# Attention block on eight cores: variance about a pivot, halved query and key weights, warm-ups with zeros, and GpSimd scaling the next image's input

## The chip, the cores and the metric

One Trainium2 chip, the same program on its 8 cores, each with two of the 16 images. The metric is the device time in microseconds of the slowest core. Engines: TensorE (PE), VectorE (DVE), ScalarE (ACT), GpSimd (POOL), SyncE (SP, which issues most transfers).

## What is computed

```python
def _group_norm(x, scale, bias):                     # 8 groups of 32 channels
    mean = xg.mean(axis=(2, 3, 4), keepdims=True)
    var = xg.var(axis=(2, 3, 4), keepdims=True)
    xg = (xg - mean) * jax.lax.rsqrt(var + EPS)
    return xn * scale[None, :, None, None] + bias[None, :, None, None]
# x: (16, 256, 32, 32); N = 1024 tokens, 8 heads of d = 32
xn = _group_norm(x, gn_scale, gn_bias).reshape(B, Cc, N)
q = jnp.einsum('oc,bcn->bon', wq, xn) + bq[None, :, None]   # k, v alike
attn = jnp.einsum('bhcn,bhcm->bhnm', q, k) * (1.0 / jnp.sqrt(jnp.float32(d)))
attn = jax.nn.softmax(attn, axis=-1)
out = jnp.einsum('bhnm,bhcm->bhcn', attn, v).reshape(B, Cc, N)
out = jnp.einsum('oc,bcn->bon', wo, out) + bo[None, :, None]
return x + out.reshape(B, Cc, H, W)
```

## The kernel before

Channels lie on partitions in two tiles (t), tokens along the free axis in two halves of 512 (h). The four chunks of an image's input, in the order (h, t), are 128x512 each. Weights and activations are split into a high part, rounded to fp32r by ScalarE, and a low part, the difference, made by VectorE; a projection is the sum of high·high, low·high and high·low products (`SPLIT_TERMS`).

An image has four sections (two groups of four heads, two halves of tokens) of eight steps, so 32 steps. In a step TensorE computes four scores products (line 995), ScalarE two exponentials of 128x1024 (line 554), TensorE the eight products with the values (line 1008). The sums of the exponentials are kept by adding tiles: GpSimd adds the first two tiles of a section (line 448, at steps 1, 9, 17 and 25), VectorE the others (line 767, 2048 columns at a time). All other work is strewn among the steps by tables written out by hand, which give step, bank and job: `PROLOGUE` for what runs ahead of the first step, `FIRST_JOBS` and `SECOND_JOBS` for the two images. Jobs are the parts of q and k (line 935, drained by lines 467 and 721), the values (line 836), norms of q and k (lines 961 and 732), sums of exponentials, output projections (line 1067, residuals in line 708), the mean (line 970) and variance (line 973) of the group norm, and the bound.

The bound: the softmax is shifted by a bound on the scores worked out from the norms. `decide` (lines 636 to 662, VectorE) drains it and writes `loose` (line 655). The engines load it (lines 866 to 870 for TensorE) and branch; in group 1 of image 0 this stands between steps 15 and 16, so that no score of step 16 starts before it (`DECISIONS`).

The group norm of image 1 and its input's scaling run inside image 0: statistics (line 585) at steps 1 and 2, the mean at step 3, the variance at step 4, the power −0.5 on GpSimd (line 422) at step 5, gain and offset (lines 596 to 601) at step 6. Each of the four chunks is then rounded by ScalarE (`round_x`, line 493) at steps 11, 13, 16 and 17 (`X_STEPS`), behind its exponentials, and one step later scaled (`scale_x`, line 611) and split (`split_x`, line 620) by VectorE, ahead of the adds of that step. `scaled` has two buffers.

In the prologue TensorE runs fp32 warm-up products of `group_mean` (`warm_up`, line 1016): 4 after the first chunk of x, 3 after the last, 1 after the mean, 2 after the variance, 1 after the power and 2 after the offset. Then come q(0,0) and k(0,0), one after the other. The queue of SP loads x, then wq, wk, wv, wo, 256 KB each (lines 379 to 385); ScalarE's queue loads the second halves of x.

```python
            def gains(b):
                dve.wait_ge(rstd_ready, b + 1)
                nc.vector.tensor_tensor(gn[:, GAIN, :], gn[:, RSTD, :], vec[:, GN_SCALE, :], ALU.mult)\
...
                nc.vector.tensor_tensor(gn[:, TMP, :], gn[:, MEAN, :], gn[:, GAIN, :], ALU.mult).then_inc(gn_link, 1)
...
                nc.vector.tensor_tensor(gn[:, OFFSET, :], vec[:, GN_BIAS, :], gn[:, TMP, :], ALU.subtract)\
```

## Time and profile before

| | |
|---|---|
| time, median of 3 runs | 221.31 us (221.26 to 221.32) |
| the profiled execution | 221.29 us; its slowest core has a span of 219.5 us |
| spans of cores 0 to 7 | 216.7, 219.5, 218.7, 218.4, 217.3, 219.2, 219.5, 219.5 us |
| granted TensorE clock, mean | 0.981 on core 1, 0.997 on core 5, 1.000 on the others |
| busy, share of the span (slowest core) | TensorE 94%, VectorE 78%, ScalarE 75%, GpSimd 27% |
| the chain that ended last | TensorE 48%, VectorE 7%, ScalarE 5% of the span |

The span runs from the first to the last instruction of a core; the profiled execution's time is 1.8 us more. Shares are means over stages that differ, so stretches and single instructions are read for what bounds each. "Granted clock 1.00" is 2.4 GHz, 0.50 is 1.2 GHz. An entry in brackets behind an instruction is the idle time of its engine ahead of it and what ended that. A count behind a TensorE row is of passes: an fp32 product counts twice.

### The profile page before, as it was taken

The numbers are of one execution on the slowest core, as the hardware profiler recorded it, in microseconds if no ns is written. First come the engines' busy times: TensorE is split into PE (matmuls) and PEld (weight loads), VectorE is DVE, ScalarE is ACT, GpSimd is POOL, SyncE is SP. The second block draws the span as 40 slices with busy tenths as digits, with TensorE's granted clock in tenths as the row PEclk, the third lists the DMA queues.
The fourth block names the chain that finished last, engine by engine and source line by source line (L and its number), as shares of the span: only waits on it lengthen the run. The fifth ranks groups of instructions, "written<-read, shape, count | busy, mean of one in ns | idle before, by whom it ended". The sixth has DMA issues, their size and how long they took to land.

```text
span 219.5 us, 3350 instructions; the slowest of 8 cores (216.7 to 219.5 us)
## 1 busy us (share of the span) xinstructions
PE 206.3 (94%) x1234; PEld 108.7 (50%) x1234; DVE 170.3 (78%) x217; ACT 165.5 (75%) x182; POOL 58.2 (27%) x30
## 2 busy tenths in 40 slices
PE   2799999999998999989999999999999999999991
PEld 2577866555323535546655455554554334345340
DVE  2586554898799999993999399988997599298662
ACT  2256596999899779986888879995779599676700
POOL 8517744130800080005200260008000800440000
PEclk9999999999999999999999999999999999999999
DMA  7924550333400032323000043330020200000022
GB/s 140 342 97 174 213 191 3 143 145 136 153 1 0 3 143 96 145 83 113 0 4 0 0 148 143 145 143 3 0 99 35 61 3 1 0 0 3 32 63 96
DMA packets 10260, 18.12 MB, mean 83 GB/s; under 512 B 1280, under 2 KB 2304, under 8 KB 10240
## 3 DMA queue, kind: packets, MB, share of 16 engines
q1 hardware_dynamic: 9808, 17.33, 22.6%
q10 hardware_dynamic: 432, 0.53, 0.7%
q8 instruction: 12, 0.20, 0.4%
q14 instruction: 8, 0.07, 0.1%
HBM read 3.18 MB, written 2.10 MB: 24 GB/s over the span
## 4 chain that ended last, share of the span: by engine, by line
PE 48%; DVE 7%; ACT 5%; issue 5%; DVEq 0%; ACTq 0%
PE st L995 17%; PE po L1008 15%; PE pj L836 6%; ACT probs L554 5%; PE pj L901 3%; PE pj L935 3%; DVE acc_v L767 2%; DVE xl L620 1%; PE po L901 1%; PE pj L1067 1%; DVE scaled L611 1%; DVE part_l L721 1%; DVE scratch L685 1%; DVE xs L708 0%; PE pj L995 0%
## 5 line engine op out<-in xcount | busy, mean ns | idle before, releaser
L554 ACT ACTIVATE probs<-st,neg_bound 128x1024 f32<-128x1024 f32 x124 | 131.8, 1117 | 27.1 <-PE st L995 24.2
L767 DVE TENSOR_TENSOR acc_v<-acc_v,probs 128x2048 f32<-128x2048 f32 x34 | 77.8, 2288 | 2.9 <-ACT probs L554 1.1
L995 PE MATMUL st<-qs,ks 128*128 128x512 f32 x244 | 75.6, 422 | 1.6 <-ACT probs L554 1.3
L448 POOL TENSOR_TENSOR acc_g<-probs 128x1024 f32<-128x1024 f32 x16 | 38.3, 2417 | 118.3 <-ACT probs L554 118.3
L1008 PE MATMUL po<-probs,v 128*32 128x512 f32 x512 | 63.4, 600 | 0.0
L995 PEld LDWEIGHTS st<-qs,ks 128*128 128x128 f32 x244 | 40.2, 188 | 41.5 <-ACT probs L554 30.5
L1008 PEld LDWEIGHTS po<-probs,v 128*32 128x32 f32 x512 | 12.5, 108 | 29.0 <-issue 27.5
L767 DVE TENSOR_TENSOR acc_v<-acc_g,probs 128x2048 f32<-128x2048 f32 x8 | 18.3, 2284 | 2.9 <-POOL acc_g L448 2.9
L721 DVE SCALAR_TENSOR_TENSOR part_l<-pj,vec,part_h 128x512 fp32r<-128x512 f32 x12 | 9.0, 746 | 7.3 <-ACT part_h L467 7.3
L685 DVE STREAM_TRANSPOSE scratch<-pj 128x512 f32<-128x512 f32 x7 | 5.0, 713 | 11.5 <-PE pj L901 11.5
L1016 PE MATMUL st<-group_mean 128*128 128x128 f32 x26 | 7.6, 455 | 5.7 <-DMA xs<-x 5.4
L585 DVE BATCH_NORM_STATS2 bn<-xs 128x6 f32<-128x512 f32 x8 | 5.0, 682 | 6.2 <-DMA xs<-x 4.8
L1016 PEld LDWEIGHTS st<-group_mean 128*128 128x128 f32 x26 | 6.1, 326 | 6.4 <-issue 4.2
L493 ACT ACTIVATE xh<-xs,gn 128x512 fp32r<-128x512 f32 x8 | 6.2, 815 | 3.6 <-DVE gn L601 3.6
L467 ACT ACTIVATE part_h<-pj,vec 128x512 fp32r<-128x512 f32 x12 | 8.3, 689 | 0.8 <-PE pj L935 0.8
L417 POOL MEMSET ks<- 128x4096 f32 x2 | 7.0, 3514 | 5.2 <-DVE xl L620 5.2
L483 ACT ACTIVATE squares<-part_h 128x512 bf16<-128x512 f32 x13 | 8.4, 646 | 0.0
L620 DVE TENSOR_TENSOR xl<-scaled,xh 128x512 fp32r<-128x512 f32 x8 | 7.6, 961 | 0.1
L708 DVE SCALAR_TENSOR_TENSOR xs<-pj,out_bias,xs 128x512 f32<-128x512 f32 x8 | 5.8, 745 | 2.1 <-PE pj L836 1.3
L901 PE MATMUL pj<-acc_v,ones 128*32 128x512 f32 x56 | 7.4, 599 | 0.0
L417 POOL MEMSET qs<- 128x4096 f32 x2 | 7.0, 3516 | 0.1
L506 ACT ACTIVATE v<-pj 128x512 f32<-128x512 f32 x8 | 4.8, 602 | 2.5 <-PE pj L836 2.5
(147 smaller groups left out, 208.5 us busy)
## 6 DMA issues: line engine op xcount, KB each, us to landing
qs<-part_h SPq DMA_DIRECT2D x16, 256.0 KB, 2.5
ks<-part_h SPq DMA_DIRECT2D x12, 256.0 KB, 2.5
qs<-part_l SPq DMA_DIRECT2D x8, 256.0 KB, 2.5
ks<-part_l SPq DMA_DIRECT2D x6, 256.0 KB, 2.5
out<-xs SPq DMA_DIRECT2D x3, 512.0 KB, 4.3
xs<-x SPq DMA_DIRECT2D x1, 1024.0 KB, 7.5
ks<-oh SPq DMA_DIRECT2D x4, 256.0 KB, 2.5
xs<-x SPq DMA_DIRECT2D x2, 256.0 KB, 4.6
```

Source lines behind the costliest of these rows:

```text
L417: nc.gpsimd.memset(rows[:, g, :, :].bitcast(F32), value).then_inc(rows_set, 1)
L448: nc.gpsimd.tensor_tensor(acc_g[:, hs, :], probs[:, (T - 1) % RING, hs, :], probs[:, T % RING, hs, :], ALU.add).then_inc(added_g, 1)
L483: nc.scalar.activation(squares[:, n % 2, :], high[:, HALF * h:HALF * h + HALF].bitcast(F32), ACT.Square).then_inc(squared, 1)
L554: nc.scalar.activation(probs[:, T % RING, 2 * h:2 * h + 2, :], score_pairs[pair_of_scores(2 * T + h)], ACT.Exp, bias=neg_bound[:, g:g + 1] ...
L620: nc.vector.tensor_tensor(xl[:, t, hs], scaled[:, i % 2, :], xh[:, t, hs].bitcast(F32), ALU.subtract).then_inc(x_split, 1)
L721: nc.vector.scalar_tensor_tensor(out=low[:, hs], in0=bank[:, :], scalar=vec[:, BQ + int(kind == "k"), g:g + 1], in1=high[:, hs].bitcast(F3 ...
L767: nc.vector.tensor_tensor(acc_v[:, :, :], before[:, :, :], probs[:, T % RING, :, :], ALU.add).then_inc(added_v, 1)
L836: ins = nc.tensor.matmul(bank, lhs(a, t), rhs(c, t), start=i == 0, stop=i == len(terms) - 1)
L901: ins = nc.tensor.matmul(bank[D * j:D * j + D, :], ones[:, :], tile[:, j, :], start=start, stop=stop)
L995: ins = nc.tensor.matmul(score_pairs[pair_of_scores(k)][:, j, :], ks[:, g, 2 * e + j, P * m:P * m + P], qs[:, g, 2 * e + j, HALF * h:HALF ...
L1008: ins = nc.tensor.matmul(po[S % 2][D * j:D * j + D, :], v[:, T // STEPS % 2, m, P * g + D * j:P * g + D * j + D], probs[:, T % RING, j, :] ...
L1016: nc.tensor.matmul(st[0][:, 0, 0:P], group_mean[:, :], group_mean[:, :], start=True, stop=True)
```

## The change

1. *Variance about a pivot.* The mean job is now a product of `group_mean` with the means of the two first halves, and waits for three of the four statistics, which are taken in the order t0h0, t0h1, t1h0, t1h1. The variance job is four fp32 products (eight passes): the group mean of the deviations from that pivot, the spread with eps, and the negative mean of the deviations. VAR takes two small operations in place of one; DEV and TMP are made ahead of the power, so that OFFSET (one operation per tile) and GAIN follow it directly.
2. *Halved weights.* wq and wk are loaded, rounded and split by columns of 128, in the order q0, k0, v, q1, k1, o. The second halves are rounded and split at the end of the prologue. The splits of q0 and k0 stand behind the variance's drain.
3. *Warm-ups.* 128x256 products in bf16 of the zeroed tile `squares` in place of fp32 products of `group_mean`: 14 after the first chunk of x (none after the last), 4 after the mean, 9 after the variance, 3 after the power, 5 after the offset.
4. `first_products` interleaves the twelve products of q(0,0) and k(0,0), starting with those of the first chunk.
5. *Jobs.* The bias goes from the prologue to step 1, v(2) from step 1 to the prologue, sums 2 from step 18 to 17, and tile 18 is added at its usual place.
6. *GpSimd.* Behind its adds at step 9 it makes `xh` and `scaled` of chunks 0 and 1 and `scaled` of chunks 2 and 3 (line 454 of the changed kernel), the last two each waiting for the split two chunks earlier. ScalarE rounds chunks 2 and 3 alone, at steps 15 and 17. VectorE's four scalings of image 1 are gone, its splits are at steps 13, 15, 16 and 18.
7. *Tail.* The last output products of tile 0 are finished before those of tile 1 begin.

GpSimd's order, around step 9 of image 0 (`acc_g` is its sum of two tiles, `gn` the power). Before:

```order
L448 TENSOR_TENSOR acc_g<-probs 128x1024 x2
L422 TENSOR_TENSOR gn<-gn 128x2
L448 TENSOR_TENSOR acc_g<-probs 128x1024 x14
```

And of the change:

```order
L490 TENSOR_TENSOR acc_g<-probs 128x1024 x2
L446 TENSOR_TENSOR gn<-gn 128x2
L490 TENSOR_TENSOR acc_g<-probs 128x1024 x2
L454 TENSOR_SCALAR xh<-xs,gn 128x512
L454 TENSOR_SCALAR scaled<-xs,gn 128x512
L454 TENSOR_SCALAR xh<-xs,gn 128x512
L454 TENSOR_SCALAR scaled<-xs,gn 128x512 x3
L490 TENSOR_TENSOR acc_g<-probs 128x1024 x12
```

Six instructions came in between the adds of step 9 and those of step 17.

VectorE's order from the reduction of a part's norms at step 10 to `head_largest`, with which the decision begins (`xl` is a split of the next image's x, `acc_v` an add). Before:

```order
L732 TENSOR_REDUCE norms<-pj 128x1
L767 TENSOR_TENSOR acc_v<-acc_g,probs 128x2048
L732 TENSOR_REDUCE norms<-pj 128x1
L631 TENSOR_TENSOR by_head<-head_sb,norms 128x64
L611 TENSOR_SCALAR scaled<-xs,gn 128x512
L620 TENSOR_TENSOR xl<-scaled,xh 128x512
L767 TENSOR_TENSOR acc_v<-acc_v,probs 128x2048 x2
L640 TENSOR_REDUCE head_largest<-pj 128x8
```

And of the change:

```order
L788 TENSOR_REDUCE norms<-pj 128x1
L833 TENSOR_TENSOR acc_v<-acc_g,probs 128x2048
L788 TENSOR_REDUCE norms<-pj 128x1
L687 TENSOR_TENSOR by_head<-head_sb,norms 128x64
L833 TENSOR_TENSOR acc_v<-acc_v,probs 128x2048
L675 TENSOR_TENSOR xl<-scaled,xh 128x512
L833 TENSOR_TENSOR acc_v<-acc_v,probs 128x2048
L696 TENSOR_REDUCE head_largest<-pj 128x8
```

The scaling is gone and the split stands one add later.

The diff, cut to its core:

```diff
@@ -76,21 +76,20 @@
     (6, ("mean",)), (7, ("var",)), (0, ("q", 0, 0, 1)), (1, ("k", 0, 0, 1)), (4, ("k", 1, 0, 1)),
     (2, ("norm", "q", 0, 0, 1)), (5, ("q", 1, 0, 1)), (3, ("norm", "k", 0, 0, 1)), (2, ("norm", "k", 1, 0, 1)),
     (3, ("norm", "q", 1, 0, 1)), (6, ("v", 0, 1)), (7, ("bound", 0, 1)), (7, ("v", 1, 1)),
-    (6, ("bias",)),
+    (6, ("v", 2, 1)),
 ]
 
 PROLOGUE_DRAINS = [
     ("mean",), ("var",), ("q", 0, 0, 1), ("k", 0, 0, 1), ("norm", "q", 0, 0, 1), ("norm", "k", 0, 0, 1),
     ("norm", "k", 1, 0, 1), ("norm", "q", 1, 0, 1), ("bound", 0, 1), ("k", 1, 0, 1), ("q", 1, 0, 1),
-    ("bias",),
 ]
 
 FIRST_JOBS = [
-    (1, 6, ("v", 2, 0)), (2, 7, ("v", 3, 0)), (3, 6, ("q", 0, 1, 0)),
+    (1, 7, ("bias",)), (2, 7, ("v", 3, 0)), (3, 6, ("q", 0, 1, 0)),
...
     (7, 6, ("k", 0, 1, 0)), (8, 7, ("norm", "k", 1, 1, 0)), (9, 6, ("q", 1, 1, 0)), (9, 7, ("sums", 1)),
     (10, 7, ("norm", "k", 0, 1, 0)), (11, 7, ("norm", "q", 1, 1, 0)), (13, 7, ("bound", 1, 0)),
-    (17, 6, ("q", 0, 0, 1)), (18, 7, ("sums", 2)), (19, 6, ("k", 1, 0, 1)), (20, 7, ("norm", "q", 0, 0, 1)),
+    (17, 6, ("q", 0, 0, 1)), (17, 7, ("sums", 2)), (19, 6, ("k", 1, 0, 1)), (20, 7, ("norm", "q", 0, 0, 1)),
     (21, 6, ("k", 0, 0, 1)), (22, 7, ("norm", "k", 1, 0, 1)), (23, 6, ("q", 1, 0, 1)),
     (24, 7, ("norm", "k", 0, 0, 1)), (25, 6, ("v", 0, 1)), (25, 7, ("sums", 3)), (26, 7, ("norm", "q", 1, 0, 1)),
...
@@ -109,13 +108,20 @@
 RUNS_OF_LAST_PAIRS = {(B - 1, STEPS - 6): True, (B - 1, STEPS - 2): False}
 
 
-LATE_TILES = (18,)
-
-
-STATS_STEPS, AGGREGATE_STEP, RSTD_STEP, GAINS_STEP, X_STEPS = (1, 1, 2, 2), 3, 5, 6, (11, 13, 16, 17)
-
-
-BOUND_LINKS = 5
+LATE_TILES = ()
+
+
+STATS_STEPS, AGGREGATE_STEP, RSTD_STEP, GAINS_STEP, X_STEPS = (1, 1, 2, 2), 3, 5, 6, (None, None, 15, 17)
+
+X_READY_STEP, GPS_ROUNDED = 9, (0, 1)
+
+X_SPLIT_STEPS = (13, 15, 16, 18)
...
+
+            def scale_x(b, i, out, signal):
+
+                h, t = CHUNKS[i]
+                hs = slice(HALF * h, HALF * h + HALF)
+                pool.wait_ge(gain_ready, b + 1)
+                pool.wait_ge(offset_ready, CT * b + t + 1)
+                nc.gpsimd.tensor_scalar(out, xs[:, b, t, hs], gn[:, GAIN, t:t + 1], gn[:, OFFSET, t:t + 1],
+                                        ALU.mult, ALU.add).then_inc(signal, 1)
+
+            def ready_x(b, i):
+
+                h, t = CHUNKS[i]
+                if i in GPS_ROUNDED:
+                    pool.wait_ge(job_filled, BODIES[b - 1].number(("q", 1, 1, 0)))
+                    scale_x(b, i, xh[:, t, HALF * h:HALF * h + HALF], gps_rounded)
+                pool.wait_ge(x_split, len(CHUNKS) * b + i - 1)
+                scale_x(b, i, scaled[:, i % 2, :], x_scaled)
 
             nc.gpsimd.memset(gn[:, POWER, :], -0.5).then_inc(gps_constants, 1)
             nc.gpsimd.memset(ident[:, :], 0.0).then_inc(gps_constants, 1)
...
                     if s == RSTD_STEP and not bd.last:
-                        rstd(bd.drained(("var",)))
+                        rstd(bd.b + 1)
 
         @block.scalar
...
-                nc.vector.tensor_tensor(gn[:, GAIN, :], gn[:, RSTD, :], vec[:, GN_SCALE, :], ALU.mult)\
-                    .then_inc(gn_link, 1)
-                dve.wait_ge(gn_link, 1 + (CT + 3) * b + CT + 2)
-                nc.vector.tensor_tensor(gn[:, TMP, :], gn[:, MEAN, :], gn[:, GAIN, :], ALU.mult).then_inc(gn_link, 1)
-                dve.wait_ge(gn_link, 1 + (CT + 3) * (b + 1))
-                nc.vector.tensor_tensor(gn[:, OFFSET, :], vec[:, GN_BIAS, :], gn[:, TMP, :], ALU.subtract)\
-                    .then_inc(offset_ready, 1)
+                dve.wait_ge(gn_link, 1 + GN_LINKS * (b + 1))
+                for t in range(CT):
+                    nc.vector.scalar_tensor_tensor(out=gn[:, OFFSET, t:t + 1], in0=gn[:, TMP, t:t + 1],
+                                                   scalar=gn[:, RSTD, t:t + 1], in1=vec[:, GN_BIAS, t:t + 1],
+                                                   op0=ALU.mult, op1=ALU.add).then_inc(offset_ready, 1)
+                    if t == 0:
+                        nc.vector.tensor_tensor(gn[:, GAIN, :], gn[:, RSTD, :], vec[:, GN_SCALE, :], ALU.mult)\
+                            .then_inc(gain_ready, 1)
 
             def scale_x(b, i):
 
                 h, t = CHUNKS[i]
                 hs = slice(HALF * h, HALF * h + HALF)
-                dve.wait_ge(offset_ready, b + 1)
-                if len(CHUNKS) * b + i >= 2:
-                    dve.wait_ge(x_split, len(CHUNKS) * b + i - 1)
+                dve.wait_ge(gain_ready, b + 1)
+                dve.wait_ge(offset_ready, CT * b + t + 1)
+                if i >= 2:
+                    dve.wait_ge(x_split, i - 1)
                 nc.vector.tensor_scalar(scaled[:, i % 2, :], xs[:, b, t, hs], gn[:, GAIN, t:t + 1],
                                         gn[:, OFFSET, t:t + 1], ALU.mult, ALU.add).then_inc(x_scaled, 1)
...
                 elif job[0] == "mean":
+                    dve.wait_ge(gn_link, 1 + GN_LINKS * (bd.b + 1) + CT)
                     nc.vector.tensor_tensor(gn[:, DEV, :], mv[:, :, 0], bank[:, 0:CT], ALU.subtract).then_inc(gn_link, 1)
-                    dve.wait_ge(gn_link, 1 + (CT + 3) * (bd.b + 1) + CT + 1)
+                    dve.wait_ge(gn_link, 1 + GN_LINKS * (bd.b + 1) + CT + 1)
                     for t in range(CT):
                         deviation_t = gn[:, DEV, t:t + 1]
...
                 elif job[0] == "var":
-                    nc.vector.tensor_scalar(gn[:, VAR, :], bank[:, 0:CT], EPS, None, ALU.add).then_inc(job_drained, 1)
+                    for t in range(CT):
+                        nc.vector.tensor_scalar(gn[:, VAR, t:t + 1], bank[:, t:t + 1], bank[:, 2 * CT + t:2 * CT + t + 1],
+                                                bank[:, CT + t:CT + t + 1], ALU.mult, ALU.add).then_inc(var_ready, 1)
+                    dve.wait_ge(job_drained, bd.drained(("mean",)))
+                    nc.vector.tensor_tensor(gn[:, DEV, :], bank[:, 2 * CT:3 * CT], gn[:, MEAN, :], ALU.subtract)\
...
-                        if s - 1 in X_STEPS:
-                            scale_x(bd.b + 1, X_STEPS.index(s - 1))
-                            split_x(bd.b + 1, X_STEPS.index(s - 1))
+                        for i in range(len(CHUNKS)):
+                            if s == X_SPLIT_STEPS[i]:
+                                split_x(bd.b + 1, i)
                     if s > 0 and (T - 1) % MB in vector_tiles((T - 1) // MB) and T - 1 not in LATE_TILES:
...
                 return ins
+
+            def first_products(p):
...
+                done = {}
...
+                for i in range(2):
+                    product(i, 0, 0, 0)
+                    product(i, 1, 0, 0)
+                product(0, 0, 0, 1)
+                product(0, 1, 0, 1)
+                product(0, 0, 1, 0)
+                product(1, 0, 0, 1)
+                product(0, 0, 1, 1).then_inc(job_filled, 1)
+                product(1, 1, 0, 1)
+                product(1, 0, 1, 0)
+                product(1, 0, 1, 1).then_inc(job_filled, 1)
 
...
                 elif job[0] == "mean":
-                    pe.wait_ge(gn_link, 1 + (CT + 3) * (bd.b + 1) + CT)
-                    ins = nc.tensor.matmul(bank[:, 0:CT], group_mean[:, :], mv[:, :, 0], start=True, stop=True)
+                    pe.wait_ge(stats_link, len(CHUNKS) * (bd.b + 2) - 1)
+                    ins = nc.tensor.matmul(bank[:, 0:CT], group_mean[:, :], bn[:, :, 0, 1], start=True, stop=True)
                 elif job[0] == "var":
                     pe.wait_ge(spread_ready, CT * (bd.b + 2))
-                    ins = nc.tensor.matmul(bank[:, 0:CT], group_mean[:, :], gn[:, SPREAD, :], start=True, stop=True)
+                    pe.wait_ge(constants, 3 + P // D)
+                    nc.tensor.matmul(bank[:, 0:CT], group_mean[:, :], gn[:, DEV, :], start=True, stop=True)
+                    nc.tensor.matmul(bank[:, CT:2 * CT], group_mean[:, :], gn[:, SPREAD, :], start=True, stop=False)
+                    nc.tensor.matmul(bank[:, CT:2 * CT], group_mean[:, :], eps[:, :], start=False, stop=True)
+                    ins = nc.tensor.matmul(bank[:, 2 * CT:3 * CT], minus_group_mean[:, :], gn[:, DEV, :],
+                                           start=True, stop=True)
                 elif job[0] == "bias":
...
 
                 for i in range(products):
-                    nc.tensor.matmul(st[0][:, 0, 0:P], group_mean[:, :], group_mean[:, :], start=True, stop=True)
-
+                    nc.tensor.matmul(st[0][:, 0, 0:HALF // 2], squares[:, 0, 0:P], squares[:, 0, 0:HALF // 2],
+                                     start=True, stop=True)
+
+            pe.wait_ge(zeros_set, 1)
+            pe.wait_ge(x_first[0][0], 16)
+            warm_up(14)
             pe.wait_ge(constants, 1 + P // D)
-            pe.wait_ge(x_first[0][0], 16)
-            warm_up(4)
-            pe.wait_ge(x_first[CT - 1][NH - 1], 16)
-            warm_up(3)
...
                 if job == ("mean",):
-                    warm_up(1)
+                    warm_up(4)
                 elif job == ("var",):
-                    warm_up(2)
+                    warm_up(9)
                     pe.wait_ge(rstd_ready, 1)
-                    warm_up(1)
+                    warm_up(3)
                     pe.wait_ge(offset_ready, 1)
-                    warm_up(2)
+                    warm_up(5)
             row_maxima(0, 0, len(PROLOGUE_DRAINS), 1)
 
...
@@ -1082,8 +1189,7 @@
             pe.wait_ge(o_rounded, ALL_SECTIONS)
             for t in range(CT):
                 out_terms(pj[t][:, :], t, 1, hs, SPLIT_TERMS[:2])
-            pe.wait_ge(o_split, ALL_SECTIONS)
-            for t in range(CT):
+                pe.wait_ge(o_split, ALL_SECTIONS)
                 out_terms(pj[t][:, :], t, 1, hs, SPLIT_TERMS[2:]).then_inc(job_filled, 1)
 
 
```

## Rows read from the trace of the kernel before

**Rows 1.** Windows, core 7: busy (instructions) per engine, granted TensorE clock, DMA share, GB/s.

```profile
core 7 of [0, 1, 2, 3, 4, 5, 6, 7], span 219.5 us
28.20:56.90 28.70, 28.43 (x175) 16.68 (x174) 20.50 (x28) 25.03 (x31) 9.91 (x5) 1.00 0.33 120
56.90:69.00 12.10, 11.79 (x70) 3.99 (x68) 11.76 (x15) 12.10 (x13) 2.38 (x2) 1.00 0.18 66
71.00:94.60 23.60, 22.37 (x138) 11.17 (x138) 23.15 (x21) 20.48 (x25) 5.19 (x2) 1.00 0.24 90
94.60:172.00 77.40, 77.39 (x490) 41.18 (x490) 63.30 (x69) 63.01 (x67) 16.12 (x7) 1.00 0.19 69
```

**Rows 2.** Timeline, VectorE ahead of the decision: start, busy us, instruction [idle before <-releaser].

```profile
60.39 0.28 DVE L732 TENSOR_REDUCE norms<-pj 128x1 f32<-128x128 f32 x1
60.59 2.28 DVE L767 TENSOR_TENSOR acc_v<-acc_g,probs 128x2048 f32<-128x2048 f32 x1
...
63.25 0.54 DVE L611 TENSOR_SCALAR scaled<-xs,gn 128x512 f32<-128x512 f32 x1
63.83 0.69 DVE L620 TENSOR_TENSOR xl<-scaled,xh 128x512 fp32r<-128x512 f32 x1
...
69.87 0.14 DVE L655 TENSOR_SCALAR loose<-running 1x1 int32<-1x1 f32 x1
```

**Rows 3.** Timeline, TensorE behind the decision and at the next section; ScalarE ahead of it.

```profile
71.55 1.17 PE L995 MATMUL st<-qs,ks 128*128 128x512 f32 x4 [0.73 <-ACT probs L554]
...
94.61 0.73 PE L935 MATMUL pj<-xh,wqh 128*128 128x512 f32 x2 [0.69 <-DVE part_l L721]
...
61.38 0.82 ACT L493 ACTIVATE xh<-xs,gn 128x512 fp32r<-128x512 f32 x1
```

**Rows 4.** Timeline, GpSimd: a fill of 128x4096 and a subtraction of two 128x512.

```profile
1.57 3.51 POOL L417 MEMSET ks<- 128x4096 f32 x1
...
26.48 1.30 POOL L436 TENSOR_TENSOR wol<-probs,woh 128x512 fp32r<-128x512 f32 x1 [1.61 <-DVE neg_bound L659]
```

**Rows 5.** Timeline, GpSimd's pairs of steps 9 and 17, and VectorE beside the second.

```profile
54.55 4.73 POOL L448 TENSOR_TENSOR acc_g<-probs 128x1024 f32<-128x1024 f32 x2 [8.71 <-ACT probs L554]
76.46 5.19 POOL L448 TENSOR_TENSOR acc_g<-probs 128x1024 f32<-128x1024 f32 x2 [17.18 <-ACT probs L554]
...
76.55 2.86 DVE L620 TENSOR_TENSOR xl<-scaled,xh 128x512 fp32r<-128x512 f32 x1
79.33 0.74 DVE L721 SCALAR_TENSOR_TENSOR part_l<-pj,vec,part_h 128x512 fp32r<-128x512 f32 x1
79.99 1.95 DVE L611 TENSOR_SCALAR scaled<-xs,gn 128x512 f32<-128x512 f32 x1
```

**Rows 6.** Windows, core 1, prologue; columns as in rows 1.

```profile
10.00:13.00 3.00, 1.65 (x10) 1.27 (x10) 1.67 (x9) 1.26 (x2) 0.61 (x1) 1.00 1.03 323
13.20:19.50 6.30, 6.17 (x16) 4.75 (x17) 5.80 (x14) 4.14 (x6) 0.96 (x1) 0.50 0.32 129
```

**Rows 7.** Timeline, TensorE: eight small passes of the bias, two of the variance of image 1.

```profile
27.52 0.95 PE L979 MATMUL pj<-vec,probs 128*128 128x1 f32 x8
...
41.32 0.38 PE L973 MATMUL pj<-gn,group_mean 128*128 128x2 f32 x2
```

**Rows 8.** Prologue, core 7: timelines of VectorE and TensorE, and the exponentials by source line.

```profile
7.17 1.88 DVE L585 BATCH_NORM_STATS2 bn<-xs 128x6 f32<-128x512 f32 x3 [2.38 <-DMA xs<-x]
...
10.04 0.16 DVE L742 TENSOR_TENSOR gn<-mv,pj 128x2 f32<-128x2 f32 x1 [0.68 <-PE pj L970]
...
15.45 1.05 PE L935 MATMUL st<-xh,wql 128*128 128x512 f32 x2
...
19.29 0.63 PE L935 MATMUL po<-xh,wkh 128*128 128x512 f32 x2
...
L554 ACT ACTIVATE probs<-st,neg_bound x124: 1102/1116/1162, 27.2 to 207.9; 128x1024 f32<-128x1024 f32 x124
```

**Rows 9.** Timeline, tail: VectorE's last split and TensorE's last products.

```profile
213.15 0.69 DVE L703 TENSOR_TENSOR xl<-scratch,xh 128x512 fp32r<-128x512 f32 x1
...
214.20 0.63 PE L1067 MATMUL pj<-xl,woh 128*128 128x512 f32 x2
```

124 lines of the change are left out of this document (88 added, 36 removed).

## The prediction

> **What bounds the kernel now.** I read, in this order, the spans of the cores, the busy time by stretch, the timeline of each engine about the decision of image 0, the prologue, and the tail. The slowest core has a span of 219.5 us [rows 1]; the profiled execution took 221.29 us and the median is 221.31, so 1.8 us lie around the span and a change of the span is a change of the time. From 28.2 to 56.9 and from 94.6 to 172 TensorE is busy 28.43 of 28.70 and 77.39 of 77.40 us [rows 1]: there only its work counts. From 56.9 to 69 all three of TensorE, VectorE and ScalarE are full (11.79, 11.76 and 12.10 of 12.10), and from 71 to 94.6 VectorE is (23.15 of 23.60) [rows 1].
>
> Between these lies the decision. After step 15 TensorE may not go on until it knows whether the bound is loose, and VectorE comes to that late: in that stretch its idle time is 0.34 us, and line 655 comes at 69.87 [rows 2]. TensorE sits idle 0.73 us before 71.55 [rows 3]. What makes VectorE later before line 655 makes the program longer, one for one, unless it is given back by 94.6, where TensorE last waits for VectorE (0.69 us, line 721) [rows 3].
>
> **Prices that only bounds give.** The new GpSimd instruction, a tensor_scalar of 128x512, is in no row. GpSimd writes 128x4096 in 3.51 us, one eighth of which, with 0.1 for a start, is 0.54; two inputs of 128x512 took 1.30 [rows 4]. One input lies nearer to the first: I take 0.7, with 0.54 and 1.30 as ends. In a sentence by itself: the Trainium skill (GPSIMD Engine Reference, 4.1 Engine selection) calls a one-input operation there roughly line-rate; by it the price would be at the low end and my sum 0.6 lower.
>
> What such an instruction costs VectorE shows at 76.46. While GpSimd's two adds of a pair ran, VectorE's subtraction of line 620 took 2.86 instead of 0.69 us and its scaling 1.95 instead of 0.54, GpSimd's pair 5.19 instead of 4.73; but line 721, which reads one of its inputs from PSUM, kept its 0.74 [rows 2, 5]. So two streams that both want the port take turns by whole instructions. In a full VectorE each GpSimd instruction of length p delays it by about p − 0.13 (it overlaps the tail of the one it waited for: the subtraction resumed with 0.56 of its 0.69 left).
>
> **The change part by part.**
>
> *GpSimd's part.* GpSimd ends its pair of step 9 at 54.55 + 4.73 = 59.3 [rows 5] and now issues four instructions at once (xh, scaled, xh, scaled), then two that wait for splits. VectorE at that time is in its full stretch: transposes, two-input operations and adds of 2.28 us [rows 2]. Each GpSimd instruction gets in between two of them. The first four cost 4 × (0.7 − 0.13) = 2.28. Two reductions of 0.28 read PSUM and can run beside: −0.5. Line 611 at step 12 is gone: −0.57 with its gap. The fifth instruction starts as soon as split 0 is done, and falls among VectorE's adds before the decision: +0.3, since the sixth waits for split 1, which is behind the decision chain. Sum **+1.5**; with p = 0.54 it is +0.9, with 1.30 +3.9. Both ends delay line 655. The order rows of the two engines show it: all six stand ahead of the next adds of GpSimd, and no VectorE instruction but one scaling has left the place ahead of the decision.
>
> *ScalarE* loses two rounds of about 0.82 [rows 3] ahead of the decision. In a stretch where ScalarE is full that lets TensorE finish step 15 some 1.2 us sooner, but only to wait for the decision: worth nothing to the end. After the decision VectorE loses three scalings (the last is the one of 1.95) and line 620 no longer meets GpSimd's adds at the same place (2.86 against 0.69) [rows 5]: up to 5 us less in the stretch that VectorE bounds. TensorE's own work there is 22.37 of 23.60 [rows 1], so at most 1.2 is to be had, and I count only the 0.69 at 94.6: **−0.7**.
>
> *TensorE's clock.* Idle time before the resumption grows from 0.73 to 0.73 + 1.5 + 1.2, about 3.5 us. In the prologue of core 1 TensorE had a granted clock of 1.00 (2.4 GHz), was idle 1.35 of the 3 us from 10 to 13, and then ran at 0.50 (1.2 GHz) from 13.2 to 19.5, though 6.17 of 6.30 us busy [rows 6]. If the same comes behind the longer idle, 6.3 us at half clock hold 3.1 us less work; part of it lies beside VectorE's limit. Ends 0 and +3.1; I take **+1.7**, the middle, since the only row of a fall speaks for it but is from another stage. The 0.73 idle of before was not followed by a fall (clock 1.00 from 71 to 94.6 [rows 1]).
>
> *Pivot variance, image 1.* Its job at step 4 has eight small passes in place of two; TensorE is full there [rows 1]. Eight passes took 0.95 (line 979), two 0.38 [rows 7]: **+0.6**. The other moves keep the work: bias to step 1 and v(2) into the prologue trade places, 0.95 us against six products of v, in two stretches where TensorE is busy alike. Sums(2) at step 17 instead of 18: nothing.
>
> *Prologue.* Of the terms on the chain to the gains [rows 8]: VectorE's wait for the mean product, 0.68 before line 742, goes, since the mean is taken from three statistics earlier (−0.7). The second statistic takes the chunk from ScalarE's own queue, which need not wait for the second one of SP's; if it has landed, one of the three statistics at 7.17 leaves the chain (−0.6). Six more small passes at half clock: from 0.57 at full clock [rows 7] to twice that, +1.2. One more VAR operation +0.15, one link fewer in the gains −0.2. Sum −0.15, I say **−0.2**. The moved weight splits lie under GpSimd's pow. The halved weights bring q's and k's first halves earlier; TensorE waits for the gains, not for weights, so nothing. Ends: −1.2 when the small passes run at full clock, +0.6 when the queue of warm-ups stands before a product that is ready (nine, three and five of them, in no row). Where the clock rises is part of this: on core 7 a pair of products took 1.05 at 15.45 and 0.63 at 19.29 [rows 8]; 2 us sooner would be worth 0.9, 2 us later as much on the other side.
>
> *Tail.* Tile 0's low product may go once line 703 has ended, at 213.84, where it now goes at 214.20, behind tile 1's high ones [rows 9]: its residual starts 0.36 sooner, and tile 1's follows it on VectorE. Tile 1's last product ends 0.1 later: **−0.25**.
>
> Sum: +1.5 + 1.7 − 0.7 + 0.6 − 0.2 − 0.25 = +2.65, that is 221.3 + 2.65 = 223.95, about **224.0**. By the ends of one cost at a time: p 223.4 to 226.4, the clock 222.3 to 225.4, the prologue 223.0 to 224.8.
>
> **Rivals.**
> - *A, the port does not bind.* GpSimd's instructions fall beside operations with one input in SBUF, or are so short that VectorE loses less than it is given. Then line 655 comes 0.45 sooner (the scaling that left), the idle does not grow to a fall of the clock, and the sum is −0.2 + 0.6 − 0.45 − 0.7 − 0.25 = −1.0: **220.3**, faster; with the prologue at its good end 219.3. For it: line 721 kept its length beside GpSimd [rows 5], and VectorE sheds 5 us in the two stretches. Against it: the 2.86 and 1.95 [rows 5], and that VectorE is full with two-input adds [rows 1, 2]. It decides from the point where four GpSimd instructions delay VectorE by less than some 0.6 together. Chance 0.34.
> - *B, the port binds but the clock stays.* +2.65 − 1.7: **222.3**, slower. For it: the page has no fall outside the prologue. Chance 0.25.
> - *C, the warm-ups of zeros do not raise the clock as the old ones do.* The products of the prologue would stay at half clock up to 3 us longer, +1.5 over any case; the first score then starts late. Only the old warm-ups are in the trace. With the main case it gives **225.5**. Chance 0.08.
> - *Main, 224.0*: chance 0.33.
>
> **How the numbers follow.** A measurement of this kernel tells about 0.2%, 0.44 us, from no change. Slower by more: main and C (0.41) and two thirds of B (0.17), whose good end, with p = 0.54 and a better prologue, lies under 221.3: 0.58. Within: the upper quarter of A, which with a poor prologue reaches 221.6 (0.09), and a part of B (0.04): 0.13. Faster: the rest, 0.29. The range reaches from A with the prologue at its good end, 219.2, to the main case with the dear GpSimd instruction, 226.4; the slower cases alone, main and B, hold 222.0 to 226.4.
>
> **What would show each step.** Right: GpSimd's six tensor_scalars about 59.3 to 66, each with a VectorE instruction beside it that is longer than its kind by its length; line 655's counterpart 44 us or more behind the first exponential (42.7 now); TensorE idle over 2 us behind step 15; granted clock under 1 for some us behind it; no idle at the first product of the following section; eight passes of 0.9 us at step 4. Wrong: the decision less than 0.3 us later, TensorE idle under 0.7 (then A holds), clock 1.00 from there (B). The first exponential, at 27.2 now [rows 8], says what the prologue did; the end less that, 192.3 on core 7, what the rest did: I expect 195.1 for it. If the first exponential moves by more than 1 us either way, my small sum for the prologue is wrong, and the time with it.

## The result, and the profile after

| | before | changed |
|---|---|---|
| time, median of 4 runs | 221.28 us (220.96 to 221.32) | 223.02 us (222.62 to 223.43) |
| ratio | | 1.0082, 95% interval 1.006 to 1.0104 |
| profiled execution, span of its slowest core | 221.29, 219.5 (core 7) | 223.43, 221.4 (core 0) |

The change makes the kernel slower by 1.7 us, at least 1.3 and at most 2.3 by the interval. Forecast were 224.0 and a range of 219.2 to 226.4, with slower as the likeliest sign. The sign holds and the sum is 1.0 too high; but two of its terms turn out to lie elsewhere than the prediction put them. Some executions ran 6 to 11% longer, with a lower granted clock on one die; every ratio below is of the others.

Spans and granted clocks of four cores of the changed kernel, the slowest two among them:

```profile
core 0: 221.4 us, clock 0.989
core 1: 218.5 us, clock 0.999
core 2: 221.0 us, clock 0.991
core 3: 219.2 us, clock 1.000
```

Windows of core 0 of the changed kernel, columns as in [rows 1]:

```profile
25.60:29.00 3.40, 3.21 (x11) 2.86 (x12) 2.39 (x5) 1.90 (x2) 0.55 (x1) 0.50 0.53 191
56.90:73.40 16.50, 15.99 (x95) 5.85 (x93) 14.18 (x18) 14.62 (x16) 15.85 (x7) 1.00 0.13 50
75.20:97.00 21.80, 21.80 (x136) 10.79 (x137) 18.86 (x19) 18.61 (x21) 7.97 (x3) 1.00 0.26 97
97.00:175.00 78.00, 78.00 (x493) 41.39 (x492) 61.95 (x69) 64.02 (x68) 16.19 (x7) 1.00 0.19 69
```

Two things stand out against [rows 1]. From 25.6 to 29.0, in the steady part just behind the prologue, TensorE has a granted clock of 0.50, 1.2 GHz; 3.4 us at that level hold 1.7 us less work. Core 2 has the same from 25.9 to 29.3, no other core has it there, and these two end last, 221.4 and 221.0. It is not the whole loss: in the four executions the slowest cores had 221.4, 220.8, 220.6 and 221.1 us at mean granted clocks of 0.989, 0.994, 0.998 and 0.999, so in two of them the slowest core had no such stretch. The slowest cores of the kernel before had 218.7 to 220.0. And the stretch behind the decision, where VectorE was the bound (23.15 of 23.60 in [rows 1]), is now TensorE's, 21.80 of 21.80 at full clock.

TensorE on core 0, at its first scores, at the variance job of step 4 and behind the decision:

```profile
25.79 2.05 PE L939 MATMUL st<-qs,ks 128*128 128x512 f32 x4 [2.13 <-issue]
27.63 0.63 PE L902 MATMUL pj<-wvh,xh 128*128 128x256 f32 x2
...
43.40 0.38 PE L1073 MATMUL pj<-gn,group_mean 128*128 128x2 f32 x2
...
44.09 0.36 PE L1076 MATMUL pj<-gn,minus_group_mean 128*128 128x2 f32 x2
44.32 0.48 PE L1099 MATMUL st<-qs,ks 128*128 128x512 f32 x1
...
75.14 1.17 PE L1099 MATMUL st<-qs,ks 128*128 128x512 f32 x4 [1.66 <-issue]
```

TensorE now waits 2.13 us before its first scores, then needs 2.05 us for four passes that take 1.16 at full clock. On the other cores this wait is 1.0 to 1.4 us; before, there was none on any core. At step 4 eight small passes hold the scores up from 43.40 to 44.32. The idle time before the scores that follow the decision is 1.66, against 0.73 [rows 3]; over the eight cores 1.20 to 1.67 against 0.69 to 0.77.

GpSimd on core 1, where the first of the new instructions does not wait for VectorE, and below it VectorE in the same stretch:

```profile
59.05 0.79 POOL L454 TENSOR_SCALAR xh<-xs,gn 128x512 fp32r<-128x512 f32 x1
59.80 0.96 POOL L454 TENSOR_SCALAR scaled<-xs,gn 128x512 f32<-128x512 f32 x1
60.74 1.19 POOL L454 TENSOR_SCALAR xh<-xs,gn 128x512 fp32r<-128x512 f32 x1
61.92 2.80 POOL L454 TENSOR_SCALAR scaled<-xs,gn 128x512 f32<-128x512 f32 x1
```

```profile
58.39 0.69 DVE L755 TENSOR_TENSOR scratch<-po,scratch 128x512 f32<-128x512 f32 x1
59.11 1.00 DVE L757 CAST oh<-scratch 128x512 fp32r<-128x512 f32 x1
60.15 1.14 DVE L759 TENSOR_TENSOR ol<-scratch,oh 128x512 fp32r<-128x512 f32 x1
61.21 0.28 DVE L788 TENSOR_REDUCE norms<-pj 128x1 f32<-128x128 f32 x1
61.41 2.65 DVE L833 TENSOR_TENSOR acc_v<-acc_g,probs 128x2048 f32<-128x2048 f32 x1
```

One GpSimd instruction takes 0.79 us, and 0.96 to 2.80 where it has to wait for VectorE. VectorE's cast takes 1.00 (on core 0, where VectorE comes first and GpSimd's first instruction takes 1.01, it takes 0.47), the subtraction 1.14 (0.69 for its kind), the add 2.65 (2.28 in [rows 2]): 0.53 + 0.45 + 0.37 = 1.35 us for the four GpSimd instructions, 0.34 each. The reduction, which reads PSUM, keeps its 0.28. The Trainium skill (SBUF — State Buffer, Who interferes with whom) says that a cast in its two-port form contends with GpSimd, that an operation with two SBUF inputs contends with a GpSimd instruction that reads SBUF, and that a tensor_reduce never contends; the operations that grow in these rows, and the one that does not, agree with that. It also says that in the two-port form whoever comes second is blocked for the whole of the other's instruction; here the cast grew by 0.53 beside an instruction of 0.79, so these rows show a part of it only.

Two small operations ahead of `loose` grow too. Core 7 before, then core 0 of the changed kernel:

```profile
63.11 0.23 DVE L631 TENSOR_TENSOR by_head<-head_sb,norms 128x64 f32<-128x64 f32 x1
69.29 0.16 DVE L645 TENSOR_TENSOR head_sum<-head_largest 128x4 f32<-128x4 f32 x1
```

```profile
66.58 0.48 DVE L687 TENSOR_TENSOR by_head<-head_sb,norms 128x64 f32<-128x64 f32 x1
72.67 0.48 DVE L701 TENSOR_TENSOR head_sum<-head_largest 128x4 f32<-128x4 f32 x1
```

From the cast to `loose` VectorE on core 0 loses 0.04 at the cast, 0.29 at the subtraction, 0.38 at the first add, 0.25 at `by_head`, 0.25 at the two adds behind it and 0.32 at `head_sum`, 1.5 us in all. The scaling that left takes 0.57 off.

Taken from TensorE's first steady scores to the sums of section 0, from there to the line that makes `loose` (line 655, now 711), the idle time, and the rest of the span:

| us | before | changed | part of the difference |
|---|---|---|---|
| first scores to first steady scores | 3.24 to 3.28 | 3.8 to 4.4; 5.28, 5.37 on cores 0, 2 | +0.5 to +1.1; +2.0 |
| steady scores to sums | 26.73 | 26.78 | 0 |
| sums to `loose` | 14.76 | 15.71 (15.96 on core 1) | +0.95 |
| resumption to the end | 146.8 to 147.9 | 146.1 to 146.8 | −0.7 to −1.1 |

The first two rows hide a trade: the bias, 0.95 us of passes, moved from the first into the second, 1.41 us of products of v moved from the second into the first, and the variance added 0.66 to the second. So 0.5 of the first row's difference is work that moved. On cores 0 and 2 another 1.5 us are lost there, and those two set the time of this execution.

### The profile page after: what moved, and what is told of

It reads as the page before. It is cut to its first block, busy times and chain, and to the rows that moved or that the text cites. A ratio compares the mean times of both kernels' runs of the same rounds, so it can differ in the third digit from the quotient of the medians.

```text
span 221.4 us, 3422 instructions; the slowest of 8 cores (217.6 to 221.4 us)
## 1 busy us (share of the span) xinstructions
PE 208.5 (94%) x1255; PEld 109.8 (50%) x1255; DVE 169.2 (76%) x224; ACT 164.6 (74%) x182; POOL 69.7 (31%) x36
## 4 chain that ended last, share of the span: by engine, by line
PE 58%; ACT 4%; issue 2%; DVE 1%; ACTq 0%
PE st L1099 21%; PE po L1112 19%; PE pj L902 6%; PE pj L1034 5%; PE pj L1000 4%; ACT probs L603 4%; PE po L1000 1%; PE pj L1174 1%; DVE xs L764 1%; PE pj L1099 0%; DVE scratch L741 0%; PE pj L1060 0%; PE pj L1065 0%; ACTq L596 0%; ACTq L594 0%
## 5 line engine op out<-in xcount | busy, mean ns | idle before, releaser
L490 POOL TENSOR_TENSOR acc_g<-probs 128x1024 f32<-128x1024 f32 x16 | 37.8, 2386 | 106.9 <-ACT probs L603 106.9
L454 POOL TENSOR_SCALAR scaled<-xs,gn 128x512 f32<-128x512 f32 x4 | 10.6, 2664 | 3.7 <-DVE xl L675 3.7
L1120 PE MATMUL st<-squares 128*128 128x256 bf16 x35 | 7.9, 417 | 4.0 <-DMA xs<-x 4.0
L1120 PEld LDWEIGHTS st<-squares 128*128 128x128 bf16 x35 | 5.2, 154 | 5.8 <-issue 4.0
L539 ACT ACTIVATE xh<-xs,gn 128x512 fp32r<-128x512 f32 x6 | 4.6, 807 | 4.2 <-DVE gn L655 4.2
L902 PE MATMUL pj<-wvh,xh 128*128 128x256 f32 x32 | 7.0, 300 | 0.0
```

The source lines that it names most:

```text
L454: nc.gpsimd.tensor_scalar(out, xs[:, b, t, hs], gn[:, GAIN, t:t + 1], gn[:, OFFSET, t:t + 1], ALU.mult, ALU.add).then_inc(signal, 1)
L490: nc.gpsimd.tensor_tensor(acc_g[:, hs, :], probs[:, (T - 1) % RING, hs, :], probs[:, T % RING, hs, :], ALU.add).then_inc(added_g, 1)
L902: ins = nc.tensor.matmul(bank, lhs(a, t), rhs(c, t), start=i == 0, stop=i == len(terms) - 1)
L1120: nc.tensor.matmul(st[0][:, 0, 0:HALF // 2], squares[:, 0, 0:P], squares[:, 0, 0:HALF // 2], start=True, stop=True)
```

## The experiments

Each ran beside the kernel before (medians 221.12, 221.13 and 221.07 in three groups). "+1.5 us" is the ratio's excess over 1 times 221.1. Edits are to the changed kernel unless it says otherwise, and are cut to their core. Rows, waits and stretches are of one profiled execution each, eight cores.

**1. The changed kernel without GpSimd's part.** Part 6 undone, all else kept.

```
-X_STEPS = (None, None, 15, 17); X_READY_STEP, GPS_ROUNDED = 9, (0, 1)
+X_STEPS = (11, 13, 16, 17);     X_READY_STEP, GPS_ROUNDED = None, ()
-                        for i in range(len(CHUNKS)):
-                            if s == X_SPLIT_STEPS[i]:
-                                split_x(bd.b + 1, i)
+                        if s - 1 in X_STEPS:
+                            scale_x(bd.b + 1, X_STEPS.index(s - 1))
+                            split_x(bd.b + 1, X_STEPS.index(s - 1))
```

> The changed kernel with its sixth part undone: ScalarE rounds all four chunks at steps 11, 13, 16, 17 and VectorE scales and splits them a step later; the rest is as changed. Theory P (the port costs about as much at the decision as it gives back behind it): from the sums of section 0 to the decision 14.8 us as before (15.7 in the changed kernel), TensorE idle there 0.7 to 0.8 instead of 1.6; behind the decision 0.7 more, with TensorE's idle 0.69 at the third section back. In all 223.0 - 0.95 + 0.7, about 222.8. Rival G (GpSimd's part is the whole loss): 221.3 or less, and nothing given back behind the decision.

Measured: 1.0068 (1.0042 to 1.0094), +1.5 us. Sums to `loose` are back at 14.77 and the idle time at 0.56 to 0.64, so the +0.95 is GpSimd's, and `by_head` and `head_sum` take 0.22 to 0.23 and 0.16 again. The rest of the span is 147.0 to 148.2, 0.8 to 1.4 us longer, and the wait of [rows 3] at the next section is back (0.7 us, from the groups of instructions of TensorE on core 0):

```profile
L1034 PE MATMUL pj<-xl,wkh 128*128 128x512 f32 x12 | 4.0, 403 | 0.7 <-DVE xl L675 0.7
```

What GpSimd takes ahead of the decision VectorE gives back behind it here. Most of the loss is elsewhere.

**2. GpSimd's part alone,** put into the kernel before.

```
-X_STEPS = (11, 13, 16, 17)
+X_STEPS = (None, None, 15, 17)
+X_READY_STEP, GPS_ROUNDED = 9, (0, 1)
+X_SPLIT_STEPS = (13, 15, 16, 18)
```

> The kernel before with the sixth part alone. Theory P: decision 0.95 later, 0.7 given back, no fall of the clock: 221.5, within 0.2% of before. Rival G: 223.0, the whole loss. Rival F (my forecast: the clock falls behind the longer idle at the decision): 223 or more, with half clock behind 71 us; that would speak for the place that I predicted.

Measured: 1.0028 (1.0009 to 1.0047), +0.6 us. Sums to `loose` 15.7 and idle 1.4 to 1.8, as in the changed kernel; rest 146.1 to 147.3 on the other cores, 0.4 less in the mean than before. One core of the eight, core 0, did what the prediction feared. Its window:

```profile
72.40:75.80 3.40, 3.40 (x16) 1.23 (x18) 3.40 (x4) 2.12 (x2) 2.05 (x1) 0.50 0.00 0
```

Behind 1.76 us of idle time it ran 3.4 us at 0.50, though busy throughout, and its rest was 148.6; seven cores with waits of 1.4 to 1.8 kept 1.00 there. The fall exists at that place, on one core now and then: of the 72 cores in the nine profiles with an idle time of 1.2 to 1.8 us there, this one had it and one in experiment 10.

**3, 4. Two guesses about the new wait at the first scores.** In 3 the warm-ups have half as many, wider products: if the wait came with the growth of TensorE's instructions, it should move. In 4 the weights are loaded and rounded whole.

```
-                warm_up(14)        # and 4, 9, 3, 5 of 256 columns
+                warm_up(7)         # and 2, 5, 1, 2 of 512 columns
```

```
-WEIGHTS = [("q", 0), ("k", 0), "v", ("q", 1), ("k", 1)]
+WEIGHTS = ["q", "k", "v"]
```

> The changed kernel with warm-ups twice as wide (512 columns of zeros) and half as many (7, 2, 5, 1, 2 for 14, 4, 9, 3, 5): about as much TensorE work, 18 instructions fewer. Theory I (a transfer of instructions, the small queue 14, which now falls on SyncE's stacking of q and k because TensorE's program is longer ahead of it, holds up one of SyncE's issues by 0.1 to 1.3 us; first scores wait, and on some cores the clock falls behind that wait): that transfer comes some us later or not in the stacking, all SyncE issues up to the first score take 0.6, the first scores wait 0.5 us less at least, no core is at half clock about 25 us, and the slowest core gains 1 to 1.7: 221.3 to 222.0. Rivals W (smaller weight transfers) and Q (interleaved products of q and k) delay the stacking: no change, 223.0.

> The changed kernel with wq and wk loaded, rounded and split whole, as before. Rival W (twice as many and half as large packets delay the later loads and the stacking): first scores wait 0.5 us less or more, time 222 or less. Theory I: the transfer of instructions stays at 20 us, one SyncE issue stays long, time 223.0 within 0.4 (two SyncE issues fewer at 8 us do not matter).

Measured: 1.0092 (1.0072 to 1.0112) and 1.0095 (1.006 to 1.0131). In 4 the waits stay at 1.04 to 1.82 and three cores fall to half clock behind them: the halving of the weights is neither gain nor loss that shows, within an interval 1.6 us wide. In 3 the transfer of instructions by queue 14, which falls among the stackings of q and k, did not move, while one by queue 8 did. My theory that TensorE's longer program brings it fell.

**5, 6. Whose is it?** The stackings are SyncE's DMAs, which bring q and k into the layout that the scores need. On core 0 of the changed kernel:

```profile
19.27 0.62 SPq L365 DMA_DIRECT2D qs<-part_l  x1
19.93 2.52 SPq L357 DMA_DIRECT2D ks<-oh  x2
22.50 0.62 SPq L365 DMA_DIRECT2D ks<-ol  x1
23.16 1.27 SPq L357 DMA_DIRECT2D ks<-oh  x2
```

An issue takes 0.62 us, two of them 1.27, but the two at 19.93 took 2.52: one lasted 1.9. In the DMA view of those 2 us:

```profile
q14 instruction: 1, 0.01, 5.0%
issues: line engine op xcount, KB each, median us to landing
ks<-oh SPq DMA_DIRECT2D x2, 256.0 KB, 3.6
```

5.0% of 16 engines for 2 us is 1.6 us of one engine, for one transfer of some 8 KB (eight of them are 0.07 MB on the profile's page); the stackings around it land after 3.6 us. Before, core 7 has no queue-14 transfer from 17 to 25, and those of ks land after 2.5; in the same window of core 0 of the changed kernel they land after 3.1. Core 0 is the worst case: on the other cores the transfer takes 0.5 to 0.7 us of an engine, and the same pair of issues 1.37 to 1.62. Experiment 5 makes q's products before k's, as before; 6 takes four instructions from ScalarE.

```
-                if job == ("q", 0, 0, 1):
-                    first_products(p)
-                elif job != ("k", 0, 0, 1):
-                    fill(Before, job, p, int(job == ("v", 0, 1)))
+                fill(Before, job, p, int(job == ("v", 0, 1)))
```

```
-                act.wait_ge(gain_ready, b + 1)
-                act.wait_ge(offset_ready, CT * b + t + 1)
+                act.wait_ge(offset_ready, CT * (b + 1))
```

> The changed kernel with the products of q(0,0) and k(0,0) one after the other, as before, in place of the interleaved ones. Theory Q (interleaving finishes q later, so that q's and with it k's stacking is late): q's first stacking 0.7 us sooner against the first product, first scores wait 0.5 us less or more, time 222.3 or less. Theory I (a transfer of instructions in the stacking): SyncE's fourth stacking issue is still long, the wait stays over 1 us on most cores, time 223 within 0.5.

> The changed kernel with one wait in place of two ahead of each of ScalarE's roundings of x: four instructions fewer in ScalarE's program ahead of the stacking, nothing else. Theory IA (the small queue 14 brings ScalarE's instructions and is released by ScalarE's place in its program; the added waits of the change moved it into the stacking): the transfer at 20 us moves 1.5 us or more later against the first stacking issue, SyncE's fourth issue takes 0.6 us, first scores wait less, and the time falls by 0.5 or more to 222.5. Theory ID (it is VectorE's): no change.

Measured: 1.0092 (1.0078 to 1.0107) and 1.0083 (1.0064 to 1.0102). Sequential products do not remove the wait (0.5 to 1.8). It is 1.6 to 1.8 on exactly those cores (0, 1, 3, 5) where a queue-8 transfer fell between 20.6 and 23.6, and 0.5 to 1.0 on the others. With four fewer instructions on ScalarE the queue-14 transfer stays where it was (18 to 22 us), so it does not look like ScalarE's.

**7, 8. Padding the kernel before.** Waits that are already met, twenty on VectorE (ten more instructions in its program) and eight on ScalarE (four more). Nothing else changes.

```
+            for i in range(20):
+                dve.wait_ge(gn_link, 1)
```

```
+            for i in range(8):
+                act.wait_ge(constants, 1)
```

> The kernel before with ten instructions more (waits that are met already) at the start of VectorE's program, where it waits for x: the number that the change adds to it. Theory ID: the first transfer of queue 14, in the kernel before about 2 us behind the first scores, comes some us sooner, at or near the stacking; where it meets a stacking issue that one takes 0.7 to 1.9 us, the first scores wait and the time rises by 0.5 to 2. Theory IA: nothing moves, 221.2.

> The kernel before with four instructions more (waits that are met already) at the start of ScalarE's program, where it waits for the weights: the number that the change adds to it. Theory IA: the first transfer of queue 14 comes up to 7 us sooner, into the stacking; first scores wait there, time 0.5 to 2 more. Theory ID: nothing moves, 221.2.

Measured: 1.0017 (0.9997 to 1.0037) and 0.9996 (0.9987 to 1.0004). Padding ScalarE moves nothing. Padding VectorE moves the queue-14 transfer from 25.7 to 28 down to 20.5 to 23.0, among the stackings, and five cores now wait 0.6 to 0.77 at the first scores where none did. DMA view of core 0 from 17 to 25, and its first scores:

```profile
q14 instruction: 1, 0.01, 0.5%
issues: line engine op xcount, KB each, median us to landing
ks<-oh SPq DMA_DIRECT2D x4, 256.0 KB, 3.1
```

```profile
25.52 1.16 PE L843 MATMUL st<-qs,ks 128*128 128x512 f32 x4 [0.77 <-DMA ks<-ol]
```

So queue 14 goes with VectorE's program, and ten more instructions of it suffice to put a transfer where it hurts. But the time hardly follows: +0.4 us with an interval that touches 1, and a median of 221.23 against 221.13; the lower end of what was expected was 0.5. On four of the five cores the stretch from the steady scores to the sums is 26.15 us in place of 26.73, so most of the wait is given back there. The transfer explains a part of the wait at the first scores, not the 1.7 us.

**9. The changed kernel with the old variance.** The pivot's products, small operations and order of the gains undone, warm-ups and all else kept.

```
-                    nc.tensor.matmul(bank[:, 0:CT], group_mean[:, :], gn[:, DEV, :], start=True, stop=True)
-                    nc.tensor.matmul(bank[:, CT:2 * CT], group_mean[:, :], gn[:, SPREAD, :], start=True, stop=False)
-                    nc.tensor.matmul(bank[:, CT:2 * CT], group_mean[:, :], eps[:, :], start=False, stop=True)
-                    ins = nc.tensor.matmul(bank[:, 2 * CT:3 * CT], minus_group_mean[:, :], gn[:, DEV, :],
-                                           start=True, stop=True)
+                    ins = nc.tensor.matmul(bank[:, 0:CT], group_mean[:, :], gn[:, SPREAD, :], start=True, stop=True)
```

> The changed kernel with the mean, the variance and the gains computed as before (mean from the aggregated statistics, one product for the variance, three small operations for the gains), the rest as changed. Theory V (the pivot costs more in small passes than it saves in waiting): step 4 of image 0 shorter by 0.66, the first product 0.4 to 0.8 sooner (four products at half clock, 1.7 us, become one, 0.6; the wait for the mean, 0.7, comes back), in all 1.0 to 1.4 less: 221.6 to 222.1. Rival: the pivot pays in the prologue, the first product is 0.3 or more later and the sum is within 0.3 of 223.0.

Measured: 0.9998 (0.9985 to 1.001): the whole loss is gone, more than the 1.0 to 1.4 us expected. Steady scores to sums fall from 26.78 to 26.1, and the first product of q comes at 12.9 to 14.1 in place of 13.1 to 15.1 (medians 13.5 and 14.75). Core 3 of the changed kernel, TensorE and VectorE:

```profile
10.16 0.55 PE L1073 MATMUL pj<-gn,group_mean 128*128 128x2 f32 x2
...
11.43 0.56 PE L1076 MATMUL pj<-gn,minus_group_mean 128*128 128x2 f32 x2
11.86 3.49 PE L1120 MATMUL st<-squares 128*128 128x256 bf16 x17
15.10 0.48 PE L922 MATMUL st<-xh,wqh 128*128 128x512 f32 x1
```

```profile
12.03 0.48 DVE L809 TENSOR_SCALAR gn<-pj 128x1 f32<-128x1 f32 x2 [1.89 <-PE pj L1076]
```

And with the old variance:

```profile
10.68 0.38 PE L1063 MATMUL pj<-gn,group_mean 128*128 128x2 f32 x2 [0.17 <-DVE gn L803]
...
14.13 0.47 PE L913 MATMUL st<-xh,wqh 128*128 128x512 f32 x1 [0.28 <-ACT xh L539]
```

```profile
11.10 0.16 DVE L808 TENSOR_SCALAR gn<-pj 128x2 f32<-128x2 f32 x1 [0.41 <-PE pj L1063]
```

The four products take from 10.16 to 11.86, 0.43 each, twice the 0.22 of the same products at step 4. The granted clock does not account for that, as it reads 1.00 in the window (columns as in [rows 1]):

```profile
10.10:11.90 1.80, 1.80 (x11) 1.77 (x10) 0.05 (x1) 0.08 (x1) 0.00 (x0) 1.00 0.83 175
```

VectorE waits 1.89 for them instead of 0.41. Then seventeen warm-ups stand in a row with no gap, and the product of q comes behind the last of them; with the old variance TensorE is ahead of its inputs on this core and waits 0.28 for ScalarE. Cores 0, 2, 4 and 6 of the changed kernel are like core 3. On cores 1 and 7 the four products take 0.9 us in all and on core 5 1.2, there is a gap between the warm-ups, and TensorE waits 0.2 for ScalarE. So the price of the pivot in the prologue depends on the core: over the eight profiles that have it, 30 of 64 cores took 1.7 us for the four products, the others 0.9 to 1.2.

When x lands differs by 2 to 3 us from core to core, so I also take the time from VectorE's first statistic to the first product, as a mean of the eight cores: 9.1 to 9.3 us in the kernel before and experiments 2 and 8, 8.7 to 9.4 in the changed kernel and experiments 1, 5, 6 and 11, 8.3 in this experiment and 8.6 in experiment 12. By that the pivot costs some 0.6 us in the prologue, and with the 0.66 at step 4 1.2 to 1.3; the ratios give 1.9 (1.1 to 2.6). The wait at the first scores stays, 1.27 to 1.40 on all cores, so the pivot does not make it; on cores 1 and 5 half clock follows it (granted clock 0.50), the four passes taking 1.83 and 1.89. Nor is the stretched issue needed for it: on cores 0 and 4 here the pair of issues took 1.26 and 1.27, and they wait 1.37.

**10. The changed kernel with the old warm-ups** (fp32 products of `group_mean`, in the old places).

```
-                    nc.tensor.matmul(st[0][:, 0, 0:HALF // 2], squares[:, 0, 0:P], squares[:, 0, 0:HALF // 2],
-                                     start=True, stop=True)
+                    nc.tensor.matmul(st[0][:, 0, 0:P], group_mean[:, :], group_mean[:, :], start=True, stop=True)
```

> The changed kernel with the old warm-ups (fp32 products of group_mean, 4, 3, 1, 2, 1, 2, with the wait for the last chunk of x). Theory Z (the zeros raise the clock some 2 us sooner): first products 0 to 0.5 sooner, since no queue of warm-ups stands ahead of them, but most of the twelve at half clock, so that the first scores are 0.5 to 1.5 later and TensorE waits little for the stacking; fewer cores at half clock behind the first scores; 222.5 to 223.5. Rival (the zeros do nothing for the clock): products at full clock from the same place, time lower by 0.3 to 0.7.

Measured: 1.0141 (1.01 to 1.0182), +3.1 us. From the first product to the first scores it is 10.4 to 12.1 us (median 11.5) against 9.9 to 11.4 (10.1). Of the first twelve passes of 512 columns, which take 0.23 us each at their short length, one to nine take 0.37 or more, on every core; in the changed kernel two to four do so on cores 0, 2 and 4 and none on the other five. The warm-ups of zeros are worth about 1.3 us; the intervals just meet, so the size is loose.

**11. Something to do in the wait.** One tile of v(1), six products, is made ahead of the first scores instead of behind them.

```
                 elif job == ("v", 1, 1):
+                    bank_free(p)
+                    value_tile(banks[BANK[p]], 1, 0)
                     products_of_first_step()
```

> The changed kernel with one tile of v(1) (six products, 0.7 us) moved ahead of the first scores, where TensorE waits 1.0 to 2.1 us for the stacking. Theory S (the wait at the first scores, and the fall of the clock behind it, are the loss of the slowest core): the wait falls to 0.3 to 1.2 us, no or one core at half clock behind 25 us, from the first scores to step 1 0.7 us less on every core; the slowest core gains 1.0 to 2.0: 221.0 to 222.0. Rival D (the decision is the loss): 0.7 less at most, 222.3.

Measured: 1.0062 (1.004 to 1.0084), +1.4 us, against 1.0082 to 1.0095 for the changed kernel and four variants of its prologue. The wait at the first scores is 0 to 0.2, no core is at half clock behind 25 us, and the slowest core has 219.8. But on six cores TensorE now waits 0.4 to 1.0 us at the scores of step 1, so much of the wait has moved: from the first product to the first steady scores it is 14.2 us in the mean, as on the six cores of the changed kernel without a fall. Core 3:

```profile
24.31 0.51 PE L902 MATMUL pj<-wvh,xh 128*128 128x256 f32 x2 [0.32 <-DVE head_largest L696]
...
25.32 1.16 PE L939 MATMUL st<-qs,ks 128*128 128x512 f32 x4
```

The ratios differ by 0.002 to 0.003, 0.4 to 0.7 us, and the intervals overlap. That the fall of the clock goes with the wait shows over all profiles: in the eight kernels whose first scores wait 0.5 to 2.1 us it follows on 16 of 64 cores, behind waits of 1.26 us or more, and in each of the eight profiles the slowest core is one of these; in the six kernels that wait 0 to 0.8 us there it follows on none of 48. In executions without a profile the place is not known; two of the seven of this kernel had a slowest core at a mean of 0.989.

**12. What paid, together:** 9, 1 and 11 in one kernel, that is the zero warm-ups, the job trade and the tail kept, pivot and GpSimd's part out, the tile of v ahead.

> The changed kernel with three edits together: old variance (as e5), the next image's x on ScalarE and VectorE (as e1), a tile of v(1) ahead of the first scores (as e11). By the sums of theories P, V and S: 223.0 - 0.2 - 1.2 - 1.3 = 220.3 to 221.0, the decision idle 0.6, below the kernel before (221.1) if all three hold. If only two of them do, 221 to 222.

Measured: 0.9959 (0.994 to 0.9977), 0.9 us faster than the kernel before and 2.7 faster than the changed one; 220.3 to 221.0 was expected, 219.86 is the median. Sums to `loose` 14.75, idle 0.57 to 0.68, first scores without a wait over 0.2, slowest span 218.2. The mean span of all cores, over all such executions, is 218.4 us before, 219.3 changed, 217.8 in experiment 9 and 216.9 here: the average core gains 1.5 us, the slowest 0.9.

## Why the prediction was right or wrong

**GpSimd's part at the decision (+1.5): right in kind, +0.95 in size.** Six instructions stand where they were said to stand, and those of VectorE beside them are longer. The instruction costs 0.79, near the 0.7 taken. The Trainium skill's roughly line-rate (GPSIMD Engine Reference, 4.1 Engine selection) went with the low end of 0.54; the measurement is half as much again. What was mis-sized is the loss of VectorE: not p less 0.13 at each large operation but 0.04 to 0.53, since the two overlap by more than half, and then 0.25 and 0.32 at `by_head` and `head_sum`, which the prediction did not count. Together 1.5 us, less the 0.57 of the scaling: +0.95, as measured. Rival A, in which the port does not bind, is refuted.

**Given back at 94.6 (−0.7): confirmed.** With GpSimd's part the rest is 0.7 to 1.1 us shorter in the changed kernel and 0.4 in experiment 2; experiment 1 takes that away and brings the wait back. So the part nets +0.3 by experiment 1 (its interval overlaps that of the changed kernel) and +0.6 by experiment 2, against the +2.5 of the prediction (1.5 + 1.7 − 0.7).

**The clock fall behind the decision (+1.7): the step that failed.** In the changed kernel no core falls there. The idle time was to reach 3.5 us and reached 1.66, which is the 0.73 of before and the 0.95 of VectorE: nothing is left for the 1.2 us by which TensorE was to finish step 15 sooner without ScalarE's two rounds. Experiment 2 shows a fall at that place on one core in eight, and all profiles together on 2 of 72, so rival B's "the clock stays" is the better reading there. A fall of just this size, 3.4 us at half clock or 1.7 us of work, did come, at a place that the prediction never priced: behind the new wait at the first scores, on cores 0 and 2, which end last. That the total carries 1.7 us for a fall is in part luck, the more so as two of the four executions, at 222.62 and 223.19 us, end on a core without one. The prediction's own check, the end less the first exponential, was put at 195.1 us; it is 194.3 and 194.6 on the two cores with the fall and 193.3 to 193.8 on the others (191.2 to 192.3 before). The two that come near do so by a fall that stands elsewhere. The sign "line 655's counterpart 44 us or more behind the first exponential" came true, 45.4 to 46.9 us, but it holds the moved work and the variance as well as the 0.95.

**Variance at step 4 (+0.6): right.** 0.92 against 0.24 us, +0.66 by experiment 9.

**Prologue (−0.2): the sum held up to the first product, the rest of it was not priced.** The earlier mean and statistics were put at −1.3: from the first statistic to the drain of the mean it is 4.6 to 5.0 us in place of 5.5 to 6.0 on the cores where the later chunks of x land some 3 us behind the first, where VectorE no longer waits for the mean (0, 2, 4, 7), and 3.5 in place of 4.0 to 4.6 on the others, where it still waits 0.57 to 0.72. That is −0.6 to −1.0. The six extra passes were put at +1.2: from the mean to the variance's drain it is 2.5 us in place of 1.2 on five cores, +1.3, and 1.7 to 2.0 on three. On the five the warm-ups queued behind hold the first product up by 0.3 to 0.6 against the three: what the prediction named as its bad end. Experiment 9 puts the pivot at +1.9 in all (1.1 to 2.6 by the intervals), the stretches of its profile at 1.2 to 1.3, of which 0.66 is step 4. It also shows that the mean comes nearly as early without the pivot (4.8 to 5.3 and 3.4 to 3.5 us), so little of the saving is the pivot's. The other side, that warm-ups of zeros are worth about 1.3 us, was not in the sum at all; rival C, in which they would not raise the clock, is refuted. The new wait at the first scores, 1.0 to 2.1 us, was not foreseen either: the prediction looked at what TensorE has to do before the scores, not at the stackings that come between.

**Tail (−0.25):** VectorE's last residual starts 1.29 us behind the last split in place of 1.49, −0.2.

What the runs give in place of the sum: pivot +1.9, zeros −1.3, GpSimd +0.3, wait and fall at the first scores +0.4 to +0.7, and the tail −0.2: +1.1 to +1.4 of the 1.7 measured. The remaining 0.3 to 0.6 is within the intervals. Each of these is what the total loses when one part is undone, and the slowest of eight cores sets the total, so they need not add up.

**Open.** How much of the first scores' wait is the instruction transfer, how much the order of the stackings, and how much that everything ahead of them came sooner: experiments 3 to 8 exclude the weights, ScalarE and the order of products as sole cause, 7 gives the transfer a share of 0.6 to 0.8 on five cores, and 9 has waits of 1.37 without a stretched issue. And why a wait of 1.3 to 2.1 us is followed by a fall on some cores and not on others with as long a one: 1.41 on core 2 of the changed kernel was, 1.32 on core 4 was not; in experiment 9, 1.29 on core 5 was and 1.40 on core 7 was not. Nor was the pivot or were the warm-ups of zeros put alone into the kernel before, so what each is worth there is not shown.

## What to carry to other kernels

Price small TensorE products on the critical chain of a prologue at the lengths that products have there, and count what is queued behind them: four products of two columns cost 0.9 us on some cores and 1.7 on others, and on the latter fillers put in to use the wait became the wait. When a change nets near zero in one part and wins in another, undo each part alone: the kernel of experiment 12 is 0.9 us faster than the one before, with parts that the whole change had buried. A wait that is new on the busiest engine can cost, on some cores, a stretch at half clock behind it, so look at its neighbours for work that can be moved into it; in experiment 11 the wait itself only moved, and what was gained was the stretch.

## What was not expected of the hardware

- The profile has DMA queues of the kind "instruction", and one transfer of theirs, some 8 KB among a core's own, takes 1.6 us of one engine in the worst case seen, with one DMA issue of SyncE stretched from 0.62 to 1.9 us and landings of 3.1 to 3.6 us where they were 2.5. Ten more instructions on VectorE moved it by some 5 us.
- The half clock behind a wait lasted 3.4 us on cores 0 and 2 of the changed kernel and core 0 of experiment 2, at a TensorE that was busy 3.2 to 3.4 of it. The one in the prologue of [rows 6] was longer, 6.3 us at least.
- In the prologue products can take twice their later length while the granted clock reads 1.00: the small ones 0.43 us and 0.22, passes of 512 columns 0.43 and 0.23.
- A fill by GpSimd seems to hold VectorE up as well. On core 3 of the changed kernel VectorE's scaling of a tile of 128x128 takes 3.23 us and ends at 5.14, just behind GpSimd's fill of 128x4096 (1.55 to 5.06); VectorE's own fills just ahead of it take 0.06 to 0.52. No run without the fill shows what the scaling takes alone:

```profile
1.91 3.23 DVE L629 TENSOR_SCALAR minus_group_mean<-group_mean 128x128 f32<-128x128 f32 x1
```

It cost nothing here, since x lands at 6.1 on this core.
